# Bias as a constant row, x1 read from PSUM by both splits, and a hinted loop edge, in a two-layer CIN and MLP kernel

**Profile.** The page is one execution under the profiler, slowest core; times in us unless marked ns, Lnnn a source line. Parts: engine busy times, 40 slices in busy tenths (PEclk is TensorE's granted clock), DMA queues, the critical chain, the costliest instruction groups (busy, mean ns, idle before and its releaser), DMA issues.

```text
span 2390.5 us, 44163 instructions
## 1 busy us (share of the span) xinstructions
PE 2217.6 (93%) x9008; PEld 1648.6 (69%) x9008; DVE 2062.8 (86%) x5494; ACT 1838.1 (77%) x6479; POOL 1004.1 (42%) x929
## 2 busy tenths in 40 slices
PE   0689999999999999999999999999999999999999
PEld 0367777777777676777777777776767777677766
DVE  1379999989989898998999899898989989999992
ACT  0368888878878787887888788788878888888884
POOL 7524444444444444344444444444444444444110
PEclk9999999999999999999999999999999999999999
DMA  3467776776777677677777767776776777677650
GB/s 87 106 144 164 165 155 153 167 162 144 162 159 159 145 165 158 142 162 163 153 153 165 164 143 163 157 163 143 164 168 145 160 160 164 141 165 161 138 108 1
DMA packets 141699, 355.13 MB, mean 149 GB/s; under 512 B 30041, under 2 KB 41217, under 8 KB 140593
## 3 DMA queue, kind: packets, MB, share of 16 engines
q0 software_dynamic: 57664, 206.71, 46.8%
q1 hardware_dynamic: 83738, 146.32, 20.3%
q10 hardware_dynamic: 72, 0.14, 0.0%
HBM read 124.88 MB, written 8.66 MB: 56 GB/s over the span
## 4 chain that ended last, share of the span: by engine, by line
PE 71%; DVE 13%; issue 8%; ACT 2%; POOL 2%; SPq 1%; DMA 1%; DVEq 1%; ACTq 0%
PE parts L920 19%; PE parts L922 18%; PE parts L921 18%; PE x_sum L884 12%; DVE lanes L805 5%; DVE p_part L681 2%; POOL rows L402 2%; ACT scaled L555 1%; DVE relu_sum L714 1%; DVE pairs L650 1%; PE turned L869 1%; DVE folded L706 1%; DMA other<-spread_from 1%; PE parts L951 1%; PE x_sum L878 1%
## 5 line engine op out<-in xcount | busy, mean ns | idle before, releaser
L920 PE MATMUL parts<-w_high,x_high 128*128 128x512 f32 (+1 forms) x2560 | 1165.5, 455 | 89.3 <-DVE lanes L805 55.8
L555 ACT ACTIVATE lanes<-parts,act_fields 128x128 f32<-128x128 f32 x3072 | 879.6, 402 | 263.0 <-PE parts L922 259.7
L805 DVE SCALAR_TENSOR_TENSOR lanes<-parts,dve_fields,lanes 128x128 f32<-128x128 f32 x3328 | 948.6, 341 | 131.3 <-PE parts L922 123.5
L921 PE MATMUL parts<-w_low,x_high 128*128 128x512 f32 (+1 forms) x2560 | 992.6, 388 | 0.0
L922 PE MATMUL parts<-w_high,x_low 128*128 128x512 f32 (+1 forms) x2560 | 992.1, 388 | 0.0
L555 ACT ACTIVATE scaled<-parts,act_fields 128x128 f32<-128x128 f32 x3072 | 845.4, 417 | 116.3 <-PE parts L922 116.3
L402 POOL DMA_INDIRECT rows<-tbl,idx x650 | 751.1, 1155 | 200.7 <-issue 199.4
L430 POOL DMA_DIRECT2D lanes<-scaled x256 | 248.1, 969 | 1106.9 <-ACT scaled L555 1080.0
L920 PEld LDWEIGHTS parts<-w_high,x_high 128*128 128x128 f32 x2560 | 482.5, 188 | 327.9 <-DVE lanes L805 113.6
L921 PEld LDWEIGHTS parts<-w_low,x_high 128*128 128x128 f32 x2560 | 483.9, 189 | 168.5 <-issue 91.4
L922 PEld LDWEIGHTS parts<-w_high,x_low 128*128 128x128 f32 x2560 | 482.0, 188 | 97.0
(11 more groups left out here) (99 smaller groups left out, 747.5 us busy)
## 6 DMA issues: line engine op xcount, KB each, us to landing
lanes<-scaled POOLq DMA_DIRECT2D x256, 768.0 KB, 7.3
other<-spread_from SPq DMA_DIRECT2D x384, 234.0 KB
one<-spread_from SPq DMA_DIRECT2D x64, 234.0 KB
rows<-tbl,idx POOLq DMA_INDIRECT x650
spread_from<-fields_t SPq DMA_DIRECT2D x64, 132.0 KB
other<-spread_from SPq DMA_DIRECT2D x64, 88.0 KB
rest<-rest SPq DMA_DIRECT2D x63, 68.0 KB
rest<-rest_low SPq DMA_DIRECT2D x63, 68.0 KB
```

The costliest lines, as they stand in the source:

```text
L555: last_one = nc.scalar.activation(into, parts[:, g % BANKS, S2 * j:S2 * (j + 1)], ACT.Copy, scale=act_fields[:, m, i:i + 1])
L805: nc.vector.scalar_tensor_tensor(out=into, in0=part, scalar=scale, in1=into if made else b2_rows[:], op0=ALU.mult, op1=ALU.add).then_inc(t ...
L920: nc.tensor.matmul(into, high, w2_high[:, w], start=True, stop=False)
L921: nc.tensor.matmul(into, high, w2_low[:, w], start=False, stop=False)
```

**Starting point.**

| what | value |
|---|---|
| time, median of 3 runs | 2389.13 us (2386.12 to 2390.07) |
| the profiled execution: its time, and its span | 2392.41 us, 2390.5 us |
| TensorE busy | 2217.6 us, 93% |
| VectorE busy | 2062.8 us, 86% |
| ScalarE busy | 1838.1 us, 77% |
| chain that ended last | PE 71%, DVE 13%, issue 8%, ACT 2% |
| ScalarE: the x1_full copy / the x1_high copy (64 of each) | 705 ns / 714 ns |
| VectorE: x1_low (64) | 681 ns |

**Reference program.**

```python
e = stack([tbl_f[ids[:, f]] for f in range(39)], axis=1)          # (2048, 39, 16) f32
x1 = relu(einsum('bhd,bmd,shm->bsd', e, e, W1) + b1[None, :, None])   # (2048, 128, 16)
x2 = relu(einsum('bhd,bmd,shm->bsd', e, x1, W2) + b2[None, :, None])  # as the helper: xk = x1, x0 = e
z = concat([x1.sum(-1), x2.sum(-1)], -1)                          # (2048, 256)
h = relu(concat([z, dense_ctx], 1) @ W_top1 + b_top1)
h = relu(h @ W_top2 + b_top2)
y = h @ W_top3
```

**Patch.** Five things are changed. b1 comes in as the last row of `w1_rest_a`, against a row of ones in the operands of the rest matmul, so that its depth grows from 102 to 105 rows and `x1_sum` holds the biased sum. ScalarE makes `x1_high` alone. VectorE makes `x1_low` straight from `x1_sum`, as max(x1_sum, 0) - x1_high. It also keeps the running sum of x1 over a tile's quarters straight from `x1_sum`, by columns, and reduces over the four dimensions once a tile in place of once a quarter. The first matmul into `x1_sum` waits for both of these reads. The loops of all five engines are built with a hint on the back edge.

```diff
-REST = sum(n for _, _, n in REST_RUNS)
+REST_PAIRS = sum(n for _, _, n in REST_RUNS)
+REST = REST_PAIRS + 1
...
+            sp.wait_ge(ones_made, 2)
...
-            with dve.Fori(1, TILES - 1) as t:
+            with nc.Fori(1, TILES - 1, engines=[dve.engine], hint_back_edge=True) as t:
...
             def keep_x1(quarter, parity, nth=None):
                 act.wait_ge(pairs_used, quarter * USES + USES)
-                if nth != 0:
-
-                    act.wait_ge(x1_low_kept, quarter)
-                    act.wait_ge(p1_part_made, quarter)
-                nc.scalar.activation(x1_full[:], x1_sum[:], ACT.Relu, bias=b1_sb[:, 0:1]).then_inc(x1_full_kept, 1)
...
-                nc.scalar.activation(x1_high[:, parity, :], x1_sum[:], ACT.Relu,
-                                     bias=b1_sb[:, 0:1]).then_inc(x1_high_kept, 1)
+                nc.scalar.activation(x1_high[:, parity, :], x1_sum[:], ACT.Relu).then_inc(x1_high_kept, 1)
...
             def split_x1(quarter, parity, part, nth=None):
-                dve.wait_ge(x1_full_kept, quarter + 1)
...
-                nc.vector.tensor_tensor(out=x1_low[:, parity, :], in0=x1_full[:],
-                                        in1=x1_high[:, parity, :].bitcast(f32), op=ALU.subtract).then_inc(x1_low_kept, 1)
-                nc.vector.tensor_reduce(out=p1_part[:, part, :], in_=x1_full[:].rearrange("p (d b) -> p b d", d=QDIMS),
-                                        op=ALU.add, axis=AX.X).then_inc(p1_part_made, 1)
+                nc.vector.scalar_tensor_tensor(out=x1_low[:, parity, :], in0=x1_sum[:], scalar=0.0,
+                                               in1=x1_high[:, parity, :].bitcast(f32),
+                                               op0=ALU.max, op1=ALU.subtract).then_inc(x1_low_kept, 1)
+                if part:
+                    dve.wait_ge(p1_summed, quarter)
+                    nc.vector.scalar_tensor_tensor(out=p1_sum[:], in0=x1_sum[:], scalar=0.0, in1=p1_sum[:],
+                                                   op0=ALU.max, op1=ALU.add).then_inc(p1_summed, 1)
+                else:
+                    if nth != 0:
+                        dve.wait_ge(p1_made, quarter // QUARTERS)
+                    nc.vector.tensor_scalar(out=p1_sum[:], in0=x1_sum[:], scalar1=0.0, scalar2=None,
+                                            op0=ALU.max).then_inc(p1_summed, 1)
...
+            from_row = REST_PAIRS // 32 * 32
+            nc.vector.memset(rest_one[from_row:REST, :, :], 1.0).then_inc(ones_made, 1)
+            nc.vector.memset(rest_other[from_row:REST, :, :], 1.0).then_inc(ones_made, 1)
...
                 if c == 0 and not head:
-                    pe.wait_ge(x1_high_kept, quarter)
+                    pe.wait_ge(x1_low_kept, quarter)
+                    pe.wait_ge(p1_summed, quarter)
...
+    w1_rest_a[REST_PAIRS] = np.asarray(inputs["L0_rec_b1"])
```

More of the change, by code:

```diff
@@ L128, in chunk_size, with dlrm_tower @@
     return sum(n for _, _, _, _, n in chunk_runs(c))
-def dlrm_tower(nc, dense_t, ids, tables, w1_a, w1_b, w1_rest_a, w1_rest_b, b1, w2_t, b2, wt1, bt1, wt2, bt2, wt3, spread_from, out):
+def dlrm_tower(nc, dense_t, ids, tables, w1_a, w1_b, w1_rest_a, w1_rest_b, w2_t, b2, wt1, bt1, wt2, bt2, wt3, spread_from, out):
     f32 = mybir.dt.float32
@@ L169, in dlrm_tower @@
         w2_low = sb("w2_low", [P, FIELDS * S2], f32r)
-        x1_full = sb("x1_full", [P, QCOLS])
         x1_high = sb("x1_high", [P, 2, QCOLS], f32r)
@@ L176, in dlrm_tower @@
         relu_sum = sb("relu_sum", [P, QDIMS, S2])
-        p1_part = sb("p1_part", [P, QUARTERS, P])
+        p1_sum = sb("p1_sum", [P, QCOLS])
         p1_t = sb("p1_t", [P, BATCH])
@@ L183, in dlrm_tower @@
         wt3_sb = sb("wt3_sb", [P, H2 // P])
-        b1_sb = sb("b1_sb", [P, 1])
         b2_rows = sb("b2_rows", [P, S2])
@@ L216, in dlrm_tower @@
         dense_sb = pairs[:].rearrange("p c n -> p (c n)")[0:DENSE, 0:BATCH]
-        h1_full = [pairs[:, BLOCKS, :], pairs[:, BLOCKS + 1, :], x1_full[:], p1_part[:].rearrange("p q b -> p (q b)")]
+        h1_full = [pairs[:, BLOCKS, :], pairs[:, BLOCKS + 1, :], act_fields[:].rearrange("p f d -> p (f d)")[:, 0:QCOLS], p1_sum[:]]
         p2_high = w2_high[:, 0:BATCH]
@@ L261, in dlrm_tower @@
         pairs_used = sem("pairs_used")
-        x1_full_kept = sem("x1_full_kept")
         x1_high_kept = sem("x1_high_kept")
         x1_low_kept = sem("x1_low_kept")
-        p1_part_made = sem("p1_part_made")
+        p1_summed = sem("p1_summed")
+        ones_made = sem("ones_made")
         p1_made = sem("p1_made")
@@ L294, in dlrm_tower @@
         REST_COPIES = 16 * 2 * len(REST_RUNS)
-        TOP_LOADS = 8
+        TOP_LOADS = 7
         block = ctx.enter_context(nc.Block())
@@ L314, in _ @@
             sp.dma_start(w1_rest_b_sb, w1_rest_b).then_inc(w1_loaded, 16)
-            sp.dma_start(b1_sb[:], b1).then_inc(top_loaded, 16)
             sp.dma_start(wt1_sb[:], wt1[0:2 * P, :].rearrange("(c p) n -> p c n", p=P)).then_inc(top_loaded, 16)
@@ L380, in tile @@
                         spread_fields(t + (q + AHEAD) // QUARTERS, (q + AHEAD) % QUARTERS)
-            with sp.Fori(0, TILES - 1) as t:
+            with nc.Fori(0, TILES - 1, engines=[sp.engine], hint_back_edge=True) as t:
                 tile(t)
@@ L454, in _ @@
             tile(0, first=True)
-            with pool.Fori(1, TILES - 1) as t:
+            with nc.Fori(1, TILES - 1, engines=[pool.engine], hint_back_edge=True) as t:
                 tile(t)
@@ L569, in _ @@
             tile(0, first=True)
-            with act.Fori(1, TILES - 1) as t:
+            with nc.Fori(1, TILES - 1, engines=[act.engine], hint_back_edge=True) as t:
                 tile(t)
@@ L812, in tile @@
                             if (d, g) == P1_AT and q == QUARTERS - 1:
-                                dve.wait_ge(p1_part_made, t * QUARTERS + QUARTERS)
+                                dve.wait_ge(p1_summed, t * QUARTERS + QUARTERS)
                                 nc.vector.tensor_reduce(out=p1_t[:, bass.ds(t * P, P)],
-                                                        in_=p1_part[:].rearrange("p q b -> p b q"),
+                                                        in_=p1_sum[:].rearrange("p (d b) -> p b d", d=QDIMS),
                                                         op=ALU.add, axis=AX.X).then_inc(p1_made, 1)
@@ L932, in _ @@
             tile(0, first=True)
-            with pe.Fori(1, TILES - 1) as t:
+            with nc.Fori(1, TILES - 1, engines=[pe.engine], hint_back_edge=True) as t:
                 tile(t)
@@ L1067 @@
         given("w1_rest_b", w1_rest_b),
-        given("b1", np.asarray(inputs["L0_rec_b1"]).reshape(S1, 1)),
         given("w2_t", W2.transpose(1, 2, 0).reshape(S1, FIELDS * S2)),
```

**After the run.** Run time went down by 2.3%.

| | before | after |
|---|---|---|
| median, runs of one chip | 2389.07 us (4 runs) | 2332.84 us (4 runs, 2330.35 to 2335.31) |
| ratio after / before | | 0.9767, 95% interval 0.975 to 0.9784 |
| span of the profiled execution | 2390.5 us | 2333.2 us |
| first dve_fields to last dve_fields (15 tiles) | 92.7 to 2192.8 us | 90.0 to 2136.5 us |

A forecast was written before the change was run, and what follows sets the result against it. The prediction took TensorE and VectorE to share the loop's limit, with VectorE's work between layer 2 groups holding banks back. It summed 2389 - 20 - 17 - 3 = 2349 us, range 2322 to 2376 us.

The forecast's parts named there:

- the shorter sum of x1 on VectorE: VectorE's 1.07 us reduction becomes a 0.68 us elementwise operation: 0.4 us in 64 quarters, 25 us, of which about 20 count.
- the hint on the loop's back edge: Before a tile's first operation VectorE stands 2.0 to 2.5 us, 27.0 us over 13 edges; hiding most was counted 17 us.
- the copy that ScalarE no longer makes: ScalarE loses a 0.7 us copy a quarter, 45 us of its time, off the chain; 3 us counted for earlier releases.
- what the banks and TensorE's own slack take up: At the back edge, the part subtracted from the hint's 1 to 2 us a tile, leaving 17 us.
- ScalarE is seldom the releaser: In the loop, ScalarE is busy 77% of the span but seldom ends another engine's wait; VectorE's 2.03 us is on the chain.
- The longer hold of x1_sum: x1_sum is held until both VectorE reads end; no new wait, as TensorE's next layer 1 matmul comes after VectorE's group 3.
- The strongest way to slower: Hint gives nothing and both PSUM reads of x1_sum take 1.07 us: 25 us more, 2414 us; slower by over 0.2%, 0.05.

**Why the prediction was right in direction and short in its sizes.**

The forecast was 2349 us (2322 to 2376), from three terms: 20 us for the shorter sum of x1 on VectorE, 17 us for the hint on the loop's back edge, 3 us for the copy that ScalarE no longer makes. Measured were 2332.84 us, 56 us less than before. It held in direction and range, and was 16 us short: the hint brought 11 us more than its term, the sum of x1 5 us more and the copy 3 us less, and 3 us lie outside the loop or in the scatter.

**The main cause** is two things, each shown by a run of its own: the hint, which removes a stall at each of the 13 turns of the loop, and the shorter sum of x1 in each of the 64 quarters (four to each of 16 tiles). The hint alone took the kernel from 2393.19 to 2362.62 us (ratio 0.9877), and adding only the new form of the sum, still read from SBUF, brought it to 2338.44 us (0.9771); the full change is at 0.9767.

**The hint: the sum gave it 17 us, and it was worth 28.** This is the term that was mis-sized most. It took off part of the 27.0 us that VectorE stood at the turns, for "what the banks and TensorE's own slack take up". The slack took little: with the hint alone the quarter with the turn shrank from 36.23 to 34.05 us, as long as the one after it, and 13 turns of 2.18 us are 28 us. Of these about 4 us came from two quarters in which TensorE's granted clock fell to the lower level after its wait; at the full clock it is 1.88 us a turn. Nothing that was lost at a turn was won back behind it: the next quarter took 34.00 us with the stalls and 34.02 us without.

**"ScalarE is seldom the releaser" failed at this place.** The forecast took VectorE's stall for the price, because the chain of waits went through it at the one turn that was read. At the other 12 turns the chain goes through ScalarE's stall, 2.87 to 3.80 us each, where VectorE's is 2.1 us in the mean; TensorE stood for ScalarE at all 13, 20.0 us in total. With the hint on VectorE alone the kernel before took 2387.82 us beside 2389.15 (ratio 0.9993): nothing, and TensorE's waits for ScalarE were still 20.0 us. So the term was worked out from an engine that did not set the time in this kernel. That it came within range is in part luck: VectorE's 27.0 us, the basis of the term, happen to lie close to what the turns cost.

**In the changed kernel it is VectorE's stall that counts.** ScalarE's stall fell there from 46.9 to 20 us without any hint, and it costs nothing: with the hint on VectorE alone the changed kernel took 2333.79 us, with hints on all engines but VectorE 2354.36 us. So the other parts of the change did shorten ScalarE's stall, but this shows only at the turn: the hint was worth 1.76 us a turn in the changed kernel and 2.18 in the one before. Most of this difference is the lower clock in two quarters; at the full clock it is 0.12 us a turn, under 2 us in all. With the hint on all engines this is gone too, which is why the copy is worth nothing in the end.

**The sum of x1: the forecast gave 20 us, and it was worth about 25.** The size per quarter was right: 1.00 us from start to next start became 0.60, and the quarters without a turn fell by 0.38 to 0.42 us. Only the discount was wrong. In 64 quarters 0.40 us are 25.6 us; with the hint in place, the new form of the sum alone brought a tile of four quarters from 136.9 to 135.3 us, 1.6 us.

**ScalarE's copy: the forecast gave 3 us, and it was nothing** within the intervals: the kernel that has the hint and the new sum but keeps both copies and the reads of SBUF has ratio 0.9771 (0.9744 to 0.9797) against 0.9767 (0.975 to 0.9784). These intervals alone leave room for 3 us; the quarters are closer, 0.1 us a tile, about 1.4 us in all.

**The longer hold of x1_sum made no wait**, as argued from the order: at 1073.02 us the second read starts, and at 1077.87 us the first layer 1 matmul, without a wait for either; and the quarters without a turn are the same to 0.04 us whether the sum reads PSUM or SBUF. **The strongest way to slower did not come**: the two reads of PSUM take 679 ns each, not 1.07 us.

The packets of the instruction queue fell with the stalls: 210 before, 185 with hints on all engines, 198 with the hint on VectorE alone in either kernel, so about one packet less a turn for VectorE's hint and about one for the others. The Trainium skill, "Runtime: NRT & Kernel Launch", section "Instruction fetch mechanics", says that a taken branch to code outside the blocks that an engine holds must first fetch it, and the engine stands meanwhile. The stall without a hint is in line with that, but no trace shows the fetch itself, so the mechanism is argued and not shown. Nor does any run here show why ScalarE's stall was 3.6 us in one kernel and 1.5 us in the other: its loop has one copy a quarter and its waits less in the second, but where the loop's ends lie in the fetched blocks was not varied, so that stays open.

**What to carry to other kernels.**

When a stage repeats, measure it from one of its operations to the same one in the next turn: here that split the 56 us into 2.61 us in each quarter with a turn and 0.40 us in each of the others, before any run was made. If several engines stall at the same place, read at every repetition which of them the chain of waits goes through: here one turn of 13 named VectorE and the other 12 ScalarE, and removing VectorE's stall alone brought nothing. Price such a place by the removal of all its stalls, as the hint on all engines did here (28 us). On an engine that is nearly full (VectorE was busy 86% of the span here), count a shorter operation from start to next start; here no discount was due.

**What the runs showed of the hardware that was not expected.**

- The hint hides the whole stall at the turn of the loop: 27.0 us of VectorE's and 46.9 us of ScalarE's idle time over 13 turns went to zero, and the quarter with a turn became as long as its neighbour (34.05 and 34.02 us with the hint alone, 33.62 and 33.60 us with the whole change).
- The stall itself depends on the engine's loop, not only on the engine: ScalarE's was 3.6 us a turn in the kernel before and 1.5 us in the changed one without hints, while VectorE's was 27.0 us over 13 turns in both.
- A maximum with one tensor of 128x512 float32 takes 679 ns on VectorE from PSUM and 416 ns from SBUF; with two tensors it is 679 ns from either.
- At two of the 13 turns of the kernel before, after waits of 1.81 and 1.90 us, TensorE's granted clock fell to 0.50 for some microseconds, and the quarter took 37.8 and 37.9 us in place of 35.9; with the hint no quarter of the loop did.
